# Causal mask of the transposed scores: from identity matmuls on TensorE to GpSimd, with the PV product one round later

## The chip, the cores and the metric

One core of a Trainium2 chip runs the kernel. Its engines work from queues of their own and meet at semaphores: TensorE (PE; its weight loads are shown as PEld), VectorE (DVE), ScalarE (ACT), GpSimd (POOL) and SyncE (SP), which issues most DMAs. The metric is the device time of one execution in microseconds.

## The reference

A transformer layer over 4 batches of 256 tokens, width 512: attention with 32 heads of 16 and 8 key heads, causal; a residual and a layer norm; a quantised gated FFN; a residual and a layer norm. What bears on the change is the attention:

```python
q = (x @ Wq + bq).reshape(b, t, h, hd).transpose(0, 2, 1, 3)
k, v = ...                                   # 8 key heads, each repeated for 4 query heads
scores = jnp.einsum('bhqd,bhkd->bhqk', q, k) * scale
mask = jnp.triu(jnp.full((t, t), -jnp.inf, dtype=scores.dtype), k=1)
attn = jax.nn.softmax(scores + mask, axis=-1)
out = jnp.einsum('bhqk,bhkd->bhqd', attn, v)
out = out.transpose(0, 2, 1, 3).reshape(b, t, d) @ Wo + bo
x = _layernorm(x + out, axis=-1)
```

## The kernel before, in words

The order of the work on every engine is written out by hand. After a start (the QKV projection of the first tiles, with each float split into a high and a low part) comes the attention loop, then the FFN.

The loop (line 586 on TensorE, and the same loop on ScalarE and VectorE) handles 32 steps, one for each batch and key head. A step's work is spread over several rounds i:

- round i: `scores0` and `scores1` compute the scores of step i with queries on the partitions, masked by an identity matmul with `later_keys`; VectorE takes the row maxima (`maxima0`, `maxima1`);
- every fourth round, at i = 4(u+1), `transpose_maxima` turns the maxima of unit u (four steps); VectorE splits them (`split_maxima`) and SyncE writes them by four DMAs into extra rows of QT, so that the transposed scores come out with the maximum already subtracted;
- round s + LAG2 (6): `scores_t(s)` computes the scores again, with keys on the partitions: two matmuls of 512 columns (the first 128 keys against all queries) and two of 256 (the last 128 keys against the last 128 queries). The causal mask is added by three more matmuls, of the bf16 identity with `early_queries`, which holds -1e30 where a query is before the key: two of 256 columns and one of 512 (lines 493, 494, 497). ScalarE takes the exponentials into `probs` (`probabilities`, three pieces; two buffers);
- round s + LAGV (7): `pv(s)` multiplies with the values and a column of ones; ScalarE copies the result to `o_cols`;
- round s + LAGT (8): `transpose_o(s)`; VectorE divides by the sums (`normalise_o`).

In rounds 17 and 18 TensorE also does the QKV projection of tokens 6 and 7 (`qkv_behind`), in 13, 14, 21 and 22 the transposition of the stacked q and k (`stacks_behind`), which ScalarE and VectorE copy to QT and KT (`copy_stacks`, lines 242 to 246). In the round that follows one of these, `scores_t` stands between `scores0` and `scores1` (line 591). Rounds 33 to 38 carry the output projection (`project`), for which GpSimd makes the low part of Wo and adds the output bias to x. ScalarE splits the first two gate-and-up tiles in rounds 30 and 31 (`GU_AT`); GpSimd makes their low parts. ScalarE issues the loads of `wo_raw` and x after the last stack, SyncE the first FFN weights after the maxima of unit 5.

GpSimd's queue before: constants, the low parts of q and k (`stack_lo`) of all eight token tiles, the low part of Wo, x plus bias, then the FFN's low parts.

Of the kernel before, what the change touches and what calls it, by code (L numbers as in the profile page):

```python
# [19 lines left out]
ALU = mybir.AluOpType  # L20
# [8 lines left out]
P = 128  # L29
# [11 lines left out]
def layer(nc, xT, x_tok, w_qkv, b_qkv, w_o, b_o, w_gate_up, w_down, out):  # L41
    D, N = xT.shape
    T = 256
# [17 lines left out]
    LAG2, LAGV, LAGT = 6, 7, 8  # L61
# [4 lines left out]
    with ctx:  # L66
# [14 lines left out]
        early_queries = keep("early_queries", [P, REP, P], BF16)  # L81
# [12 lines left out]
        with ExitStack() as first:  # L94
            sb = in_turn(first)
            o_tok = sb("o_tok", [P, TT, D], F32)
            with ExitStack() as attention:
# [11 lines left out]
                v_ones = sb("v_ones", [P, TT, KV, 2 * HD], F32)  # L109

                probs = sb("probs", [P, 2, 3, REP, P], F32)
                neg_max = sb("neg_max", [P, 2, 2, UH], F32)
                max_rows = sb("max_rows", [UH, 2, 2, T], F32R)
                o_cols = sb("o_cols", [P, 2, T], F32)
                inv_sum = sb("inv_sum", [P, 2, REP], F32)
# [50 lines left out]
        st_done, exp_done, pv_done = sem("st_done"), sem("exp_done"), sem("pv_done")  # L166
# [40 lines left out]
        GU_AT = range(STEPS - 2, STEPS)  # L207
# [97 lines left out]
        def _(pool):  # L305
# [5 lines left out]
            nc.gpsimd.memset(early_queries[:, :, :], 0.0).then_inc(zeroed, 1)  # L311
            pool.wait_ge(zeroed, 4)
# [3 lines left out]
            for m, sign_of_key in ((later_keys, -1), (early_queries, 1)):  # L316
                nc.gpsimd.affine_select(out=m[:, :, :], in_=m[:, :, :], compare_op=ALU.is_ge, fill=MASKED, base=0,
                                        pattern=[[0, REP], [sign_of_key, P]],
                                        channel_multiplier=-sign_of_key).then_inc(consts, 1)
# [6 lines left out]

            pool.wait_ge(consts, 9)
            nc.gpsimd.memset(KT[W4:P, 0, :, :].bitcast(F32), 0.0).then_inc(consts, 1)
            pool.wait_ge(consts, 10)
            nc.gpsimd.memset(KT[0:W4, 1, :, :].bitcast(F32), 0.0).then_inc(consts, 1)  # L330
            pool.wait_ge(consts, 11)
# [12 lines left out]
            for tt in range(TT):  # L344
                stack_lo(tt)
                if tt == TTH - 1:
                    for c in range(C):
                        pool.wait_ge(x_hi, C + 1 + c + 1)
                        nc.gpsimd.tensor_tensor(xl[:, c, :], x_raw[:, c, :], xh[:, c, :].bitcast(F32),
                                                ALU.subtract).then_inc(x2_lo, 1)  # L350
            for c in range(C):
                pool.wait_ge(wo_hi, c + 1)
                nc.gpsimd.tensor_tensor(wol[:, c, :], wo_raw[:, c, :], woh[:, c, :].bitcast(F32),
                                        ALU.subtract).then_inc(wo_lo, 1)
            pool.wait_ge(x1_in, 16)
            pool.wait_ge(bias_in, 32)
            for tt in range(TT):
                nc.gpsimd.tensor_tensor(x1[:, tt, :], x1[:, tt, :], bo_rows[:, :], ALU.add).then_inc(x_bo, 1)

# [23 lines left out]
        def _(pe):  # L383
# [98 lines left out]
            def scores_t(s):  # L482
# [4 lines left out]
                for a in range(2):  # L487
                    if s:
                        pe.wait_ge(exp_done, 3 * (s - 1) + a + 1)
                    elif a == 0:  # L490
                        pe.wait_ge(kv_biased, 6)
                    mm(bank[3 + a][:, :], KT[:, a, g, bh * T:bh * T + P], q, True, False, True)
                    mm(bank[3 + a][:, :].rearrange("p (h c q) -> p h c q", h=2, c=2)[:, :, 0, :], identity_bf[:, :],
                       early_queries[:, 0:2, :], False, True, True).then_inc(st_done, 1)
                if s:
                    pe.wait_ge(exp_done, 3 * s)
                mm(bank[5][:, :], identity_bf[:, :], early_queries[:, :, :].rearrange("p h q -> p (h q)"), True, False, True)
                for a in range(2):
                    last = mm(bank[5][:, a * T:(a + 1) * T], KT[:, a, g, bh * T + P:bh * T + T], q[:, :, P:T], False, a == 1, True)
                last.then_inc(st_done, 1)  # L500

            def pv(s):

                b, g, bh = at(s)
                pe.wait_ge(exp_done, 3 * (s + 1))
# [194 lines left out]
        def _(act):  # L700
# [38 lines left out]
            def probabilities(e):  # L739
                p = probs[:, e % 2]  # L740
                for a in range(3):
                    act.wait_ge(st_done, 3 * e + a + 1)
                    if a == 0 and e >= 2:
                        act.wait_ge(pv_done, e - 1)
# [398 lines left out]
```

## Time and profile before

| what | value |
|---|---|
| median of 3 runs | 378.83 us (378.73 to 379.14) |
| span of the profiled execution, first to last instruction | 376.8 us |
| TensorE busy (records overlap) | 362.8 us, 96% |
| VectorE busy | 221.3 us, 59% |
| ScalarE busy | 173.1 us, 46% |
| GpSimd busy | 87.4 us, 23% |
| mean granted TensorE clock | 0.995 of full |

The median is 2.0 us above the profiled execution's span; that much lies around the first and the last instruction. In the rows below, a timeline row is: start (us from the span's start), duration (us), engine, line, operation, tile written and tiles read, partitions x elements and type, count, and in brackets the idle time of the engine before it and what ended it. Most matmuls have line 385, the helper `mm`; they are told apart by their tiles.

### The profile page before, as it was taken

The page shows a single profiled execution, that of the slowest core. Times are in us where ns is not written, and L with a number is a line of the kernel's source. Part 1 is how long each engine was busy: PE and PEld are TensorE (multiplying, and loading weights), DVE is VectorE, ACT ScalarE, POOL GpSimd, SP SyncE. Part 2 cuts the span into 40 slices and gives each one's busy share as a digit, 9 for nine tenths or more (in the row PEclk, how much of TensorE's full clock was granted, in tenths as well). Part 3 has the DMA queues.
Part 4 walks back from the last instruction along what each step waited for, and adds up shares of the span by engine and source line. Part 5 has one row for each costly group of instructions (what it writes and reads, how often), then busy time and mean ns, then how long its engine had stood idle before and what let it go on. Part 6 is the DMA issues. An engine that isn't in the chain of part 4 may idle for free.

```text
span 376.8 us, 6131 instructions
## 1 busy us (share of the span) xinstructions
PE 362.8 (96%) x2267; PEld 281.0 (75%) x2288; DVE 221.3 (59%) x462; ACT 173.1 (46%) x313; POOL 87.4 (23%) x74
## 2 busy tenths in 40 slices
PE   7998999999999999999999999999999999999993
PEld 4886866677766766667777788888888888888882
DVE  3778676777447685753558755434533543456666
ACT  5567435566345756693443443224343432223332
POOL 9715320000011001594000132244443223000000
PEclk9999999999999999999999999999999999999997
DMA  7500000000000095000000052222012200001012
GB/s 260 201 0 0 2 4 6 0 5 2 5 0 5 0 312 198 6 3 3 2 0 0 2 169 86 83 83 81 26 60 83 83 0 0 2 0 50 36 56 83
DMA packets 8921, 18.82 MB, mean 50 GB/s; under 512 B 960, under 2 KB 2240, under 8 KB 8896
## 3 DMA queue, kind: packets, MB, share of 16 engines
q1 hardware_dynamic: 7328, 15.34, 11.7%
q10 hardware_dynamic: 1568, 3.15, 2.5%
q8 instruction: 16, 0.26, 0.3%
q14 instruction: 9, 0.07, 0.1%
HBM read 16.12 MB, written 2.10 MB: 48 GB/s over the span
## 4 chain that ended last, share of the span: by engine, by line
PE 90%; DVE 4%; DMA 2%; ACT 1%; issue 1%; SPq 1%; DVEq 0%
PE bank L385 80%; PE bank L434 5%; PE bank L523 3%; DMA wqkv_raw<-w_qkv 1%; DMA QT<-max_rows 1%; PE bank L542 1%; PE bank L568 1%; DVE qkv_rows L903 1%; SPq L271 1%; PE bank L479 0%; DVE stats L1091 0%; DVE y L1089 0%; DVE neg_max L925 0%; DVE mag L1037 0%; DVE q_int L1086 0%
## 5 line engine op out<-in xcount | busy, mean ns | idle before, releaser
L385 PE MATMUL bank<-x1T_hi,gate_up_hi 128*128 128x512 f32 x176 | 68.7, 390 | 0.6 <-issue 0.6
L385 PE MATMUL bank<-x1T_hi,gate_up_lo 128*128 128x512 f32 x176 | 68.5, 389 | 0.0
L385 PE MATMUL bank<-x1T_lo,gate_up_hi 128*128 128x512 f32 x176 | 68.5, 389 | 0.0
L751 ACT ACTIVATE probs<-bank 128x512 f32<-128x512 f32 x96 | 50.4, 598 | 38.7 <-PE bank L385 38.6
L1048 DVE TENSOR_TENSOR val<-silu_g,bank 128x512 f32<-128x512 f32 x22 | 15.1, 687 | 60.1 <-PE bank L385 58.1
L385 PE MATMUL bank<-QT,KT 128*128 128x256 f32 (+1 forms) x128 | 44.4, 419 | 0.5 <-DMA QT<-max_rows 0.5
L933 DVE TENSOR_REDUCE neg_max<-bank 128x2 f32<-128x512 f32 x64 | 40.9, 678 | 2.3 <-PE bank L385 2.3
L364 POOL TENSOR_TENSOR gate_up_lo<-gate_up_raw,gate_up_hi 128x1024 fp32r<-128x1024 f32 x11 | 27.2, 2482 | 63.2 <-ACT gate_up_hi L762 63.2
L833 ACT ACTIVATE sign<-val 128x512 bf16<-128x512 f32 x22 | 13.9, 631 | 60.2 <-DVE val L1048 60.2
L385 PE MATMUL bank<-KT,QT 128*128 128x512 f32 (+1 forms) x128 | 39.6, 409 | 1.3 <-DVE qkv_rows L903 1.3
L385 PEld LDWEIGHTS bank<-x1T_hi,gate_up_hi 128*128 128x128 f32 x176 | 33.0, 188 | 7.6 <-issue 1.0
L385 PEld LDWEIGHTS bank<-x1T_hi,gate_up_lo 128*128 128x128 f32 x176 | 33.1, 188 | 6.9
L385 PEld LDWEIGHTS bank<-x1T_lo,gate_up_hi 128*128 128x128 f32 x176 | 33.0, 188 | 6.8
L385 PE MATMUL bank<-w_down_hi,inter_q 128*128 128x512 f32 (+1 forms) x99 | 35.3, 365 | 0.0
L385 PE MATMUL bank<-w_down_lo,inter_q 128*128 128x512 f32 (+1 forms) x99 | 35.2, 365 | 0.0
L337 POOL TENSOR_TENSOR q_stack<-qkv_rows,q_stack 128x512 fp32r<-128x512 f32 x8 | 10.4, 1294 | 80.2 <-ACT q_stack L720 80.2
L385 PE MATMUL bank<-probs,v_ones 128*32 128x128 f32 (+1 forms) x512 | 27.4, 332 | 0.0
L950 DVE RECIPROCAL inv_sum<-bank 128x8 f32<-128x8 f32 x32 | 6.6, 207 | 33.8 <-PE bank L523 33.8
L385 PEld LDWEIGHTS bank<-QT,KT 128*128 128x128 f32 x128 | 24.8, 194 | 2.1 <-DMA QT<-max_rows 0.7
L385 PE MATMUL bank<-later_keys,identity_bf 128*128 128x256 bf16 (+1 forms) x78 | 23.4, 301 | 1.6 <-DVE neg_max L925 1.6
L385 PEld LDWEIGHTS bank<-KT,QT 128*128 128x128 f32 x128 | 22.9, 192 | 2.4 <-DVE neg_max L933 0.7
L385 PE MATMUL bank<-early_queries,identity_bf 128*128 128x256 bf16 (+1 forms) x93 | 24.4, 313 | 0.0
(109 smaller groups left out, 641.6 us busy)
## 6 DMA issues: line engine op xcount, KB each, us to landing
gate_up_raw<-w_gate_up SPq DMA_DIRECT2D x11, 512.0 KB, 3.5
w_down_raw<-w_down SPq DMA_DIRECT2D x11, 256.0 KB, 3.8
x<-x_tok ACTq DMA_DIRECT2D x1, 2048.0 KB, 12.5
out<-y SPq DMA_DIRECT2D x8, 256.0 KB, 2.0
wqkv_raw<-w_qkv SPq DMA_DIRECT2D x4, 384.0 KB, 5.0
xT_raw<-xT SPq DMA_DIRECT2D x1, 1024.0 KB, 4.9
wo_raw<-w_o ACTq DMA_DIRECT2D x1, 1024.0 KB, 5.2
xT_raw<-xT SPq DMA_DIRECT2D x4, 128.0 KB, 5.1
```

What stands on the lines that cost most here:

```text
L271: sp.dma_start(QT[row:row + 1, 2 * g0:2 * g0 + UH // 2, cols].bitcast(F32), max_rows[j:UH:2, u % 2, r, :].bitcast(F32)).then_inc(max_in, 16)
L337: nc.gpsimd.tensor_tensor(q_stack[:, par, :, 2 * HD:EXTRA].bitcast(F32R), q, q_stack[:, par, :, 0:HD], ALU.subtract).then_inc(q_lo, 1)
L364: nc.gpsimd.tensor_tensor(gul[:, slot], gu_raw[:, slot], guh[:, slot].bitcast(F32), ALU.subtract).then_inc(gu_lo, 1)
L385: return nc.tensor.matmul(out, lhsT, rhs, start=start, stop=stop, skip_group_check=shared)
L434: last = nc.tensor.transpose(bank[ring(tt)[j % 3]][:, k * P:(k + 1) * P], src, identity[:, :])
L523: last = nc.tensor.transpose(bank[7][:, qt * P:(qt + 1) * P], o_cols[:, s % 2, qt * P:(qt + 1) * P], identity[:, :])
L542: last = nc.tensor.transpose(bank[ot_bank(tt)][:, c * P:(c + 1) * P], o_tok[:, tt, c * P:(c + 1) * P], identity[:, :])
L751: nc.scalar.activation(dst, src, ACT.Exp, scale=SCALE).then_inc(exp_done, 1)
L833: nc.scalar.activation(sign[:, k % 2, :], val[:, k % 2, :], ACT.Sign).then_inc(sign_done, 1)
L933: nc.vector.tensor_reduce(neg_max[:, u, 1, REP * v + 2 * a:REP * v + 2 * a + 2], bank[1 + a][:, :].rearrange("p (h k) -> p h k", h=2), AX. ...
L950: nc.vector.reciprocal(inv_sum[:, :, :], o[:, :, :, HD]).then_inc(sum_inv, 1)
L1048: nc.vector.tensor_tensor(val[:, k % 2, :], silu_g[:, k % 2, :], bank[2 * k + 1][:, :], ALU.mult).then_inc(val_done, 1)
```

## The change

The three mask matmuls of `scores_t` and the tile `early_queries` go. ScalarE exponentiates the unmasked transposed scores, and GpSimd zeroes, in place, the entries of `probs` whose query is before the key: one `affine_select` of 128 x 1024 floats for each step (`mask_probs`), which waits for the step's three exponentials and raises the new semaphore `masked`. `pv` waits for that instead of for the exponentials. `probs` gets a third buffer, `pv` runs two rounds after `scores_t` instead of one (LAGV 8), `transpose_o` and `normalise_o` one round later with it (LAGT 9), so the loop has 41 rounds instead of 40. GpSimd's queue becomes a loop of its own: in each round the mask, then `stack_lo`, the low part of Wo or x plus bias where they fall. ScalarE's split of the first two gate-and-up tiles moves from rounds 30 and 31 to 38 and 39. The masks of `scores0` and `scores1` stay.

```diff
-    LAG2, LAGV, LAGT = 6, 7, 8
+    LAG2, LAGV, LAGT = 6, 8, 9
...
-                probs = sb("probs", [P, 2, 3, REP, P], F32)
+                probs = sb("probs", [P, 3, 3, REP, P], F32)
...
-        GU_AT = range(STEPS - 2, STEPS)
+        GU_AT = range(STEPS + LAG2, STEPS + LAG2 + 2)
+        BO_AT = STEPS - 2
...
-            nc.gpsimd.memset(early_queries[:, :, :], 0.0).then_inc(zeroed, 1)
-            pool.wait_ge(zeroed, 4)
+            pool.wait_ge(zeroed, 3)
-            for m, sign_of_key in ((later_keys, -1), (early_queries, 1)):
...
-            for tt in range(TT):
-                stack_lo(tt)
-                if tt == TTH - 1:
-                    for c in range(C):
-                        pool.wait_ge(x_hi, C + 1 + c + 1)
-                        nc.gpsimd.tensor_tensor(xl[:, c, :], x_raw[:, c, :], xh[:, c, :].bitcast(F32),
-                                                ALU.subtract).then_inc(x2_lo, 1)
-            for c in range(C):
+            def mask_probs(e):
+                pool.wait_ge(exp_done, 3 * (e + 1))
+                diagonal = probs[:, e % 3, 0:2].rearrange("p k h q -> p (k h) q")
+                nc.gpsimd.affine_select(out=diagonal, in_=diagonal, compare_op=ALU.is_ge, fill=0.0, base=0,
+                                        pattern=[[0, 2 * REP], [1, P]], channel_multiplier=-1).then_inc(masked, 1)
+
+            def wo_lo_part(c):
                 pool.wait_ge(wo_hi, c + 1)
                 nc.gpsimd.tensor_tensor(wol[:, c, :], wo_raw[:, c, :], woh[:, c, :].bitcast(F32),
                                         ALU.subtract).then_inc(wo_lo, 1)
-            pool.wait_ge(x1_in, 16)
-            pool.wait_ge(bias_in, 32)
-            for tt in range(TT):
+
+            def x_plus_bo(tt):
+                if tt == 0:
+                    pool.wait_ge(x1_in, 16)
+                    pool.wait_ge(bias_in, 32)
                 nc.gpsimd.tensor_tensor(x1[:, tt, :], x1[:, tt, :], bo_rows[:, :], ALU.add).then_inc(x_bo, 1)
+
+            for tt in range(TTH):
+                stack_lo(tt)
+            for c in range(C):
+                pool.wait_ge(x_hi, C + 1 + c + 1)
+                nc.gpsimd.tensor_tensor(xl[:, c, :], x_raw[:, c, :], xh[:, c, :].bitcast(F32),
+                                        ALU.subtract).then_inc(x2_lo, 1)
+            for i in range(STEPS + LAG2):
+                if i >= LAG2:
+                    mask_probs(i - LAG2)
+                if i in qkv_behind:
+                    stack_lo(qkv_behind[i])
+                if i in WO_AT:
+                    wo_lo_part(i - WO_AT[0])
+                if 0 <= i - BO_AT < TT:
+                    x_plus_bo(i - BO_AT)


             def gate_up_lo(t, slot):
...
                         pe.wait_ge(exp_done, 3 * (s - 1) + a + 1)
                     elif a == 0:
                         pe.wait_ge(kv_biased, 6)
-                    mm(bank[3 + a][:, :], KT[:, a, g, bh * T:bh * T + P], q, True, False, True)
-                    mm(bank[3 + a][:, :].rearrange("p (h c q) -> p h c q", h=2, c=2)[:, :, 0, :], identity_bf[:, :],
-                       early_queries[:, 0:2, :], False, True, True).then_inc(st_done, 1)
+                    mm(bank[3 + a][:, :], KT[:, a, g, bh * T:bh * T + P], q, True, True, True).then_inc(st_done, 1)
                 if s:
                     pe.wait_ge(exp_done, 3 * s)
-                mm(bank[5][:, :], identity_bf[:, :], early_queries[:, :, :].rearrange("p h q -> p (h q)"), True, False, True)
                 for a in range(2):
-                    last = mm(bank[5][:, a * T:(a + 1) * T], KT[:, a, g, bh * T + P:bh * T + T], q[:, :, P:T], False, a == 1, True)
+                    last = mm(bank[5][:, a * T:(a + 1) * T], KT[:, a, g, bh * T + P:bh * T + T], q[:, :, P:T], a == 0, a == 1, True)
                 last.then_inc(st_done, 1)

             def pv(s):

                 b, g, bh = at(s)
-                pe.wait_ge(exp_done, 3 * (s + 1))
+                pe.wait_ge(masked, s + 1)
                 if s:
                     pe.wait_ge(o_out, s)
                 for j in range(REP):
-                    mm(bank[6][32 * j:32 * j + 32, 0:T], v_ones[:, 2 * b, g, :], probs[:, s % 2, 0:3:2, j, :], True, False, True)
+                    mm(bank[6][32 * j:32 * j + 32, 0:T], v_ones[:, 2 * b, g, :], probs[:, s % 3, 0:3:2, j, :], True, False, True)
                 for j in range(REP):
-                    last = mm(bank[6][32 * j:32 * j + 32, P:T], v_ones[:, 2 * b + 1, g, :], probs[:, s % 2, 1, j, :],
+                    last = mm(bank[6][32 * j:32 * j + 32, P:T], v_ones[:, 2 * b + 1, g, :], probs[:, s % 3, 1, j, :],
                               False, True, True)
                 last.then_inc(pv_done, 1)

...
                 nc.scalar.copy(oh[:, tt % 2].rearrange("p c q -> p (c q)"), bank[ot_bank(tt)][:, :]).then_inc(ot_hi, 1)

             def probabilities(e):
-                p = probs[:, e % 2]
+                p = probs[:, e % 3]
                 for a in range(3):
                     act.wait_ge(st_done, 3 * e + a + 1)
-                    if a == 0 and e >= 2:
-                        act.wait_ge(pv_done, e - 1)
+                    if a == 0 and e >= 3:
+                        act.wait_ge(pv_done, e - 2)
                     if a < 2:
                         dst = p[:, 0:3:2, a:REP:2, :].rearrange("p c h q -> p h c q")
                         src = bank[3 + a][:, :].rearrange("p (h c q) -> p h c q", h=2, c=2)
```

## Rows read from the trace of the kernel before

**Rows 1.** The chain that ended last, in order of time: start us, us, what.

```profile
68.40 3.12 PE bank L385 x30
71.52 0.37 PE bank L523 x2
...
139.41 4.51 DMA QT<-max_rows
```

**Rows 2.** Four rounds: length, busy PE, PEld, DVE, ACT, POOL; clock, DMA share, GB/s.

```profile
61.41:75.60 14.19, 14.19 (x130) 9.37 (x131) 10.10 (x22) 7.79 (x17) 0.00 (x0) 1.00 0.01 3
```

**Rows 3.** Timeline of TensorE, the transposed scores of one round.

```profile
69.32 0.48 PE L385 MATMUL bank<-QT,KT 128*128 128x512 f32 x1
69.64 0.28 PE L385 MATMUL bank<-early_queries,identity_bf 128*128 128x256 bf16 x1
69.68 0.48 PE L385 MATMUL bank<-QT,KT 128*128 128x512 f32 x1
70.00 0.50 PE L385 MATMUL bank<-early_queries,identity_bf 128*128 128x256 bf16 x2
70.15 0.58 PE L385 MATMUL bank<-QT,KT 128*128 128x256 f32 x2
```

**Rows 4.** Timeline of TensorE inside a QKV projection.

```profile
99.07 0.28 PE L385 MATMUL bank<-wqkv_hi,xT_hi 128*128 128x256 f32 x1
...
99.19 0.27 PE L385 MATMUL bank<-wqkv_lo,xT_hi 128*128 128x256 f32 x1
99.19 0.19 PEld L385 LDWEIGHTS bank<-wqkv_hi,xT_lo 128*128 128x128 f32 x1
```

**Rows 5.** Timeline of round 14, VectorE's second KT copy and scores1.

```profile
82.10 0.69 DVE L246 CAST KT<-bank 64x512 fp32r<-64x512 f32 x1
...
82.47 0.58 PE L385 MATMUL bank<-QT,KT 128*128 128x256 f32 x2
...
83.05 0.47 PE L385 MATMUL bank<-KT,QT 128*128 128x512 f32 x1
```

**Rows 6.** Timelines of units 1 and 5: issues of the maxima, first use.

```profile
60.00 2.67 SPq L271 DMA_DIRECT2D QT<-max_rows  x4
...
65.82 0.48 PE L385 MATMUL bank<-QT,KT 128*128 128x512 f32 x1
...
137.37 2.67 SPq L271 DMA_DIRECT2D QT<-max_rows  x4
...
143.96 0.51 PE L385 MATMUL bank<-QT,KT 128*128 128x512 f32 x1 [0.53 <-DMA QT<-max_rows]
```

**Rows 7.** Busy time in quarter microseconds, unit 1's fourth DMA; columns as above.

```profile
63.25:63.50 0.25, 0.25 (x4) 0.23 (x2) 0.25 (x1) 0.25 (x2) 0.00 (x0) 1.00 0.14 33
```

**Rows 8.** Groups by line on GpSimd, whole span, shapes kept apart.

```profile
L364 POOL TENSOR_TENSOR gate_up_lo<-gate_up_raw,gate_up_hi 128x1024 fp32r<-128x1024 f32 x11 | 27.2, 2482 | 63.2 <-ACT gate_up_hi L762 63.2
...
L317 POOL TENSOR_SCALAR_AFFINE_SELECT early_queries<-early_queries 128x512 bf16<-128x512 bf16 x1 | 0.6, 634 | 0.0
...
L314 POOL TENSOR_SCALAR_AFFINE_SELECT identity_bf<-identity_bf 128x128 bf16<-128x128 bf16 x1 | 0.3, 292 | 0.0
```

**Rows 9.** Groups by line on GpSimd from 152 to 165 us.

```profile
L358 POOL TENSOR_TENSOR x<-x,bo_rows 128x512 f32<-128x512 f32 x5 | 6.3, 1292 | 0.0
```

**Rows 10.** Timelines of TensorE and ScalarE, the last rounds of the loop.

```profile
194.72 0.86 PE L385 MATMUL bank<-probs,v_ones 128*32 128x256 f32 x16
...
195.64 0.37 ACT L757 COPY o_cols<-bank 128x256 f32<-128x256 f32 x1 [1.39 <-PE bank L385]
...
198.54 0.60 PE L568 MATMUL bank<-identity,x 128*128 128x128 f32 x4
...
200.08 1.06 PE L542 MATMUL bank<-identity,o_tok 128*128 128x128 f32 x8 [0.28 <-DVE o_tok L952]
```

**Rows 11.** Groups by line on VectorE, 61 to 68 us, then 152 to 165.

```profile
L933 DVE TENSOR_REDUCE neg_max<-bank 128x2 f32<-128x512 f32 x5 | 3.2, 677 | 0.0
...
L933 DVE TENSOR_REDUCE neg_max<-bank 128x2 f32<-128x512 f32 x8 | 5.1, 677 | 0.0
```

More of the change, by code:

```diff
@@ L80, in layer @@
         later_keys = keep("later_keys", [P, REP, P], BF16)
-        early_queries = keep("early_queries", [P, REP, P], BF16)
         bo_rows = keep("bo_rows", [P, D], F32)
@@ L109, in layer @@
                 v_ones = sb("v_ones", [P, TT, KV, 2 * HD], F32)
-                probs = sb("probs", [P, 2, 3, REP, P], F32)
+                o_cols = sb("o_cols", [P, 2, T], F32)
+                inv_sum = sb("inv_sum", [P, 2, REP], F32)
+                probs = sb("probs", [P, 3, 3, REP, P], F32)
                 neg_max = sb("neg_max", [P, 2, 2, UH], F32)
                 max_rows = sb("max_rows", [UH, 2, 2, T], F32R)
-                o_cols = sb("o_cols", [P, 2, T], F32)
-                inv_sum = sb("inv_sum", [P, 2, REP], F32)
                 w_raw = sb("wqkv_raw", [P, C, QKV], F32)
@@ L164, in layer @@
         max_t, max_hi, max_lo = sem("max_t"), sem("max_hi"), sem("max_lo")
-        st_done, exp_done, pv_done = sem("st_done"), sem("exp_done"), sem("pv_done")
+        st_done, exp_done, masked, pv_done = sem("st_done"), sem("exp_done"), sem("masked"), sem("pv_done")
         o_out, o_t, sum_inv, o_norm = sem("o_out"), sem("o_t"), sem("sum_inv"), sem("o_norm")
@@ L315, in _ @@
                                         pattern=[[-1, P]], channel_multiplier=1).then_inc(consts, 1)
-            for m, sign_of_key in ((later_keys, -1), (early_queries, 1)):
-                nc.gpsimd.affine_select(out=m[:, :, :], in_=m[:, :, :], compare_op=ALU.is_ge, fill=MASKED, base=0,
-                                        pattern=[[0, REP], [sign_of_key, P]],
-                                        channel_multiplier=-sign_of_key).then_inc(consts, 1)
+            nc.gpsimd.affine_select(out=later_keys[:, :, :], in_=later_keys[:, :, :], compare_op=ALU.is_ge, fill=MASKED,
+                                    base=0, pattern=[[0, REP], [-1, P]], channel_multiplier=1).then_inc(consts, 1)
             nc.gpsimd.memset(q_stack[:, :, :, EXTRA:W4], 0.0).then_inc(consts, 1)
@@ L325, in _ @@
             nc.gpsimd.memset(v_ones[:, :, :, HD:2 * HD], 1.0).then_inc(consts, 1)
+            pool.wait_ge(consts, 8)
+            nc.gpsimd.memset(KT[W4:P, 0, :, :].bitcast(F32), 0.0).then_inc(consts, 1)
             pool.wait_ge(consts, 9)
-            nc.gpsimd.memset(KT[W4:P, 0, :, :].bitcast(F32), 0.0).then_inc(consts, 1)
+            nc.gpsimd.memset(KT[0:W4, 1, :, :].bitcast(F32), 0.0).then_inc(consts, 1)
             pool.wait_ge(consts, 10)
-            nc.gpsimd.memset(KT[0:W4, 1, :, :].bitcast(F32), 0.0).then_inc(consts, 1)
-            pool.wait_ge(consts, 11)
             def stack_lo(tt):
@@ L577, in _ @@
             qkv(2)
-            pe.wait_ge(consts, 11)
+            pe.wait_ge(consts, 10)
             pe.wait_ge(q_biased, 1)
@@ L716, in stack_hi @@
                 else:
-                    act.wait_ge(consts, 11)
+                    act.wait_ge(consts, 10)
                 act.wait_ge(q_biased, tt + 1)
@@ L914, in copy_stacks @@
                 if tt == 0:
-                    dve.wait_ge(consts, 11)
+                    dve.wait_ge(consts, 10)
                 for j in copied_by(tt)[1]:
```

## The prediction, made before the changed kernel was run

> **What bounds the kernel now.** I read the page's table of busy times first, then the chain of waits, then the timeline of one attention round, engine by engine, and last the places where TensorE stands still. The busy table puts TensorE far ahead of the others, but matmuls overlap in the records, so a busy share alone proves nothing. The chain of waits does: from about 53 us to 198 us it is almost nothing but TensorE, and a plain round of the attention loop is two pieces, 3.12 us of matmuls and 0.37 us of transposes, 3.49 us together [rows 1]. Over four whole rounds (14.19 us) TensorE has work for all of it at a granted clock of 1.00, while VectorE is busy for 10.10 us, ScalarE for 7.79 us and GpSimd not at all [rows 2]. So in a plain round whatever leaves TensorE's stream shortens the kernel, as long as nothing else is within reach. The FFN part behind 215 us is not touched.
>
> **What a mask costs on TensorE.** A record's start is when the matmul is taken up, so I count from end to end (start plus duration) [rows 3]. The first transposed score of 512 columns ends at 69.80, its mask at 69.92, the second score at 70.16, its mask and the full mask together at 70.50, the pair of 256-column scores behind them at 70.73. The masks add 0.12 and 0.34 us: 0.46 us a round. The scores themselves stay. Would the pair of 256-column matmuls slow down once the full mask no longer runs while their weights load? In a QKV projection 256-column float matmuls follow each other at 0.12 us although each loads weights for 0.19 us [rows 4]; the pair here takes 0.23 us, the same. I take no loss. 32 rounds have these masks: 32 x 0.46 = 14.7 us at most.
>
> **Where a round can't use it.** Two kinds of round are held by something else.
> In the rounds that follow a transposition of the q and k stacks (four: 14, 15, 22, 23) the order is scores0, transposed scores, scores1, and scores1 waits for VectorE's second KT copy. There the pair of 256-column scores ends at 83.05, the next matmul (512 columns, 0.24 us of streaming by rows 3) at 83.52, so TensorE already stood for 0.23 us; the copy ended at 82.79 [rows 5]. Shorter transposed scores only lengthen that stand. Saving taken: 0 (bounds 0 and 0.46 each). Loss against the full sum: 4 x 0.46 = 1.84 us.
> The maxima go from VectorE by DMA into QT, and the transposed scores two rounds later wait for them. For unit 5 (round 26) TensorE already stood 0.53 us for the DMA [rows 6], which landed 4.51 us after its last issue [rows 1], beside the loads of wo_raw and x1. Two rounds of transposed scores lie between issue and use, so 2 x 0.46 = 0.92 us of the saving turn into a longer stand there.
> For the units without such traffic: unit 1 was issued from 60.00 on and used at 65.82, 5.82 us later, with no stand [rows 6]; the bytes of its fourth DMA moved between 63.25 and 63.50 [rows 7]. So the landing takes between 3.5 and 5.8 us from the first issue. The room shrinks to 5.82 - 0.92 = 4.9 us in unit 6, and to 4.5 us in unit 1, because round 8 also loses its output transposition of 0.37 us [rows 1] to the longer lag. I take the landing near its lower end, since the bytes had moved by 3.5, so no new stand.
>
> **What is added.** GpSimd gets one affine_select of 128x1024 floats a round. Rows of the same operation: 292 ns at 128 columns, 634 ns at 512, so 0.89 ns a column and about 1.09 us at 1024 (an estimate); from above, the two-operand subtraction of 128x1024 takes 2.48 us [rows 8]. GpSimd is idle in a plain round [rows 2], and a new round lasts 3.49 - 0.46 = 3.03 us. In rounds 26 to 37 it also carries one wo_lo or x-plus-bias piece, 1.29 us [rows 9]: 2.4 us, still less. PV of a step comes two rounds after its scores, so the mask has over a round to end in; the new wait of PV, and the transpositions and scores queued behind it, cost 0. Should the mask take its upper end, the two pieces make 3.8 us for six rounds, late by 0.75 us more each round, some 4.5 us against a slack of about 3 us that the longer rounds with a projection (from 33 on) give back: about 1.5 us. The stack_lo pieces now stand behind masks, but the mask of that round only waits for exponentials that ScalarE does before the cast stack_lo itself waits for: 0.
> The third probs buffer keeps ScalarE's condition (PV one round before) as it was. VectorE's 10.10 us in four rounds fit 14.19 - 4 x 0.46 = 12.35 us. The constants lose a memset and an affine_select off the chain: 0.
>
> **The end.** The lag puts PV and the transposition of the outputs one round later; the first round of each falls away at the front, so TensorE's work is the same. But PV of the last step (0.8 us of the stream) now stands behind project(5) instead of ahead of it [rows 10]. Before, the last copy of o_cols was hidden behind the projection; now transpose_x1(0) waits for PV's end and a copy of 0.37 us [rows 10], which starts while the output transposition before it runs. Before, the path from the first x1 transposition (198.54) to the first of the last output tiles (200.08) took 1.54 us [rows 10]; laid out by hand with the same durations the new one is about 0.2 us longer beside the moved PV. Bounds: 0 and 0.8 (the moved PV paid once more in full). The casts of gate_up_hi move behind rounds 38 and 39, where ScalarE otherwise waits for PV; their low parts take GpSimd 2.48 us each [rows 8], and the first gate_up comes only after two projections of 12 matmuls of 512 columns, 24 x 0.24 = 5.8 us: 0. One of the casts stands in front of the square root and delays the first normalised x1; PV of the last step covers it.
>
> **Sum.** 14.7 - 1.84 - 0.92 - 0.2 = 11.7 us. Span 376.8 - 11.7 = 365.1 us; the runs shown have a median of 378.83, 2.0 us more than the profiled span, so 367.1 us.
>
> **Rivals.**
> 1. The weight loads come out from under the masks. If the 256-column pair then runs at the 0.19 us of a load [rows 4] instead of 0.12, a round saves 0.46 - 0.14 = 0.32 us, and 26 x 0.32 - 0.2 = 8.1 us: 370.7 us. Against it stands the 0.12 us spacing of the same rows. The Trainium skill (TensorE: Matmul & The Clock Gate, Back-to-back issue gap) says that the spacing of load-and-matmul pairs is set by both, and gives 81 ns at 128 columns and 131 ns at 512; a line through the two, an estimate, makes the three masks 0.33 us instead of 0.46. The trace disagrees: the 512-column matmul behind a mask ends 0.24 us after it [rows 3].
> 2. The path of the maxima becomes a wait in each unit that has no stacks or QKV in between. If it lands 6.54 us after its first issue, as in unit 5 (137.37 to 143.91) [rows 1, 6], unit 6 stands 6.54 - 4.9 = 1.6 us and unit 1 6.54 - 4.5 = 2.0 us: 3.6 us lost, 370.7 us. Against it: unit 1 landed within 5.82 us without the bulk loads.
> 3. All is saved: the copies and the DMA move along, 14.7 - 0.2 us, 364.3 us. Against it stand the two places above.
> 4. Slower: GpSimd's mask keeps VectorE out of SBUF for as long as it runs. VectorE then needs 10.10 + 4 x 1.09 = 14.5 us for four rounds, more than TensorE's 14.19, and at 2.48 us a mask 20.0 us. It decides from (14.19 - 10.10) / 4 = 1.02 us a mask on. At 1.09 us each of some seven units grows by 0.3 us, with 0.2 at the end 2.3 us: 381.1 us. Against it: VectorE's reductions take 677 ns with GpSimd idle and 677 ns with GpSimd running two-operand pieces [rows 9, 11]. The Trainium skill (SBUF — State Buffer, Who interferes with whom) states such an exclusive lock for VectorE instructions with two SBUF operands or in certain modes and excepts this reduction; the trace agrees.
> 5. The masks were free: their streaming fills gaps that stay. Then 379.0 us. Against it: TensorE's records leave no gap in four rounds.
>
> **How the numbers follow.** Forecast 0.62, rival 1 0.12, rival 2 0.12, rival 3 0.07, rival 4 0.04, rival 5 0.03. About 0.2% (0.8 us) is what a measurement here can tell from no change. Cases of the first four are faster (0.93), rival 5 is the same (0.03), rival 4 slower (0.04). The range runs from rival 3's 364.3 to just past rival 2's price, 371.3, and leaves out rivals 4 and 5 and the sum of both losses.
>
> **What would show it.** A plain round of about 3.03 us in the chain; transposed scores without bf16 records, ending 0.46 us sooner; the mask near 1.1 us on GpSimd, done before PV in every round; a stand of about 0.7 us ahead of scores1 in rounds 14, 15, 22 and 23, of about 1.4 us in round 26 and none in rounds 10 and 30; the path from x1's first transposition to gate_up as before but for 0.2 us. Plain rounds above 3.2 us, or VectorE's reductions above 0.7 us, would make the prediction wrong.

## The result and the profile after

Four executions of the changed kernel have a median of 369.12 us (368.05 to 370.08), four of the kernel before beside them 378.99 us: a ratio of 0.9738 (95% interval 0.9716 to 0.9759). The kernel is faster, by 9.9 us; 367.1 us was predicted, in a range of 364.3 to 371.3. The profiled execution took 369.57 us, its span is 367.8 us: 9.0 us shorter than before, where the sum said 11.7. The study asks where the other 2.7 us are.

The page of the kernel after first: its span, the busy table, and the groups of the mask and of one of VectorE's reductions (busy us, mean ns of one, idle time ahead and what ended it).

```profile
span 367.8 us, 5989 instructions
...
PE 350.1 (95%) x2192; PEld 275.1 (75%) x2192; DVE 222.8 (61%) x462; ACT 171.0 (47%) x313; POOL 121.3 (33%) x104
...
L344 POOL TENSOR_SCALAR_AFFINE_SELECT probs<-probs 128x1024 f32<-128x1024 f32 x32 | 35.0, 1092 | 66.0 <-ACT probs L762 65.8
...
L944 DVE TENSOR_REDUCE neg_max<-bank 128x2 f32<-128x512 f32 x64 | 40.9, 678 | 1.4 <-PE bank L399 1.4
```

TensorE lost 12.7 us of busy time and GpSimd gained 33.9; a mask takes 1.09 us, as estimated from [rows 8], and the reductions still take 0.68 us, as in [rows 11]. Now the chain of waits of the kernel after (start, us, what), which answers to [rows 1]: a plain round, the maxima of unit 5, and a piece at the end of the attention part that the chain of before did not have.

```profile
61.76 2.65 PE bank L399 x27
64.41 0.37 PE bank L534 x2
...
131.59 4.70 DMA QT<-max_rows
136.34 2.34 PE bank L399 x20
...
184.34 3.60 PE bank L399 x28
...
189.96 2.04 DVE x L990
```

A plain round is 2.65 + 0.37 = 3.02 us instead of 3.49: the masks' 0.46 us, all of it. TensorE's list of waits (us in total, times, longest) has a wait in the four stack rounds that the list of before does not have:

```profile
PE bank L399 <- DVE KT L246: 1.8, 4, 0.5
```

The timeline of TensorE in the kernel after shows the places where it stands: a stack round (it answers to [rows 5]), round 26 (to [rows 6]) and the end (to [rows 10]).

```profile
78.03 0.47 PE L399 MATMUL bank<-KT,QT 128*128 128x512 f32 x1 [0.46 <-DVE KT L246]
...
136.34 0.98 PE L399 MATMUL bank<-QT,KT 128*128 128x512 f32 x4 [1.65 <-DMA QT<-max_rows]
137.24 1.43 PE L399 MATMUL bank<-probs,v_ones 128*32 128x256 f32 x16
...
188.48 0.63 PE L579 MATMUL bank<-identity,x 128*128 128x128 f32 x4 [0.22 <-ACT o_cols L768]
...
192.04 1.11 PE L579 MATMUL bank<-identity,x 128*128 128x128 f32 x8 [0.88 <-DVE x L990]
```

Two things there were not in the prediction. Behind the stand of round 26, PV takes 1.43 us instead of 0.86 [rows 10]. What goes with it stands in the windows of the kernel after (stretch, length, busy PE, PEld, DVE, ACT, POOL; granted clock, DMA share, GB/s): TensorE, which had stood for 1.65 us, goes from full clock (2.4 GHz) to half of it (1.2 GHz) one microsecond after it starts again, and has it back at 141.2.

```profile
136.30:137.30 1.00, 0.96 (x8) 0.73 (x12) 0.00 (x0) 0.42 (x1) 0.00 (x0) 1.00 1.02 404
137.30:138.00 0.70, 0.70 (x10) 0.32 (x12) 0.00 (x0) 0.70 (x3) 0.00 (x0) 0.56 1.02 398
138.00:140.60 2.60, 2.60 (x20) 1.75 (x12) 0.91 (x3) 1.34 (x3) 2.00 (x2) 0.50 0.17 68
140.60:141.20 0.60, 0.60 (x4) 0.40 (x4) 0.60 (x2) 0.00 (x0) 0.37 (x1) 0.84 0.00 0
141.20:144.00 2.80, 2.80 (x30) 1.87 (x29) 1.79 (x5) 2.35 (x5) 0.87 (x1) 1.00 0.00 0
```

And the transposition of x1 waits 0.88 us for a normalisation on VectorE. The timeline of VectorE and GpSimd shows why: the low part of a gate-and-up tile runs on GpSimd from 189.36 to 191.71, and of two normalisations that follow each other there the first starts at 189.87 and ends only at about 192.0, 0.3 us after GpSimd is through.

```profile
189.36 2.35 POOL L378 TENSOR_TENSOR gate_up_lo<-gate_up_raw,gate_up_hi 128x1024 fp32r<-128x1024 f32 x1 [1.53 <-ACT gate_up_hi L773]
...
189.87 2.57 DVE L990 TENSOR_SCALAR x<-x,mean_var,rstd 128x512 f32<-128x512 f32 x2
```

The view of that source line (shortest, median and longest of one, ns) has the eight normalisations in one row: the median is 0.54 us, the longest 2.1. (By the timeline another, at 187.21 beside the end of the first low part, takes 0.90 us; nothing waits for it.)

```profile
L990 DVE TENSOR_SCALAR x<-x,mean_var,rstd x8: 534/538/2117, 187.2 to 202.5; 128x512 f32<-128x512 f32 x8
```

### The profile page after: what moved, and what is told of

It reads as the page before. It is cut to its first block, busy times and chain, and to the rows that moved or that the text cites. A ratio compares the mean times of both kernels' runs of the same rounds, so it can differ in the third digit from the quotient of the medians.

```text
span 367.8 us, 5989 instructions
## 1 busy us (share of the span) xinstructions
PE 350.1 (95%) x2192; PEld 275.1 (75%) x2192; DVE 222.8 (61%) x462; ACT 171.0 (47%) x313; POOL 121.3 (33%) x104
## 3 DMA queue, kind: packets, MB, share of 16 engines
q1 hardware_dynamic: 7328, 15.34, 11.9%
## 4 chain that ended last, share of the span: by engine, by line
PE 88%; DVE 6%; DMA 2%; ACT 1%; issue 1%; SPq 1%; DVEq 0%
PE bank L399 78%; PE bank L448 5%; PE bank L534 3%; DMA QT<-max_rows 1%; DVE KT L246 1%; PE bank L579 1%; DVE KT L245 1%; DMA wqkv_raw<-w_qkv 1%; PE bank L553 1%; DVE qkv_rows L914 1%; DVE x L990 1%; PE bank L493 1%; SPq L271 1%; DVE stats L1102 0%; DVE y L1100 0%
## 5 line engine op out<-in xcount | busy, mean ns | idle before, releaser
L344 POOL TENSOR_SCALAR_AFFINE_SELECT probs<-probs 128x1024 f32<-128x1024 f32 x32 | 35.0, 1092 | 66.0 <-ACT probs L762 65.8
L399 PE MATMUL bank<-KT,QT 128*128 128x512 f32 (+1 forms) x128 | 40.7, 418 | 1.8 <-DVE KT L246 1.8
L399 PE MATMUL bank<-later_keys,identity_bf 128*128 128x256 bf16 (+1 forms) x96 | 30.7, 320 | 2.8 <-DVE neg_max L936 1.6
L399 PE MATMUL bank<-QT,KT 128*128 128x256 f32 (+1 forms) x128 | 29.2, 350 | 1.6 <-DMA QT<-max_rows 1.6
L399 PEld LDWEIGHTS bank<-QT,KT 128*128 128x128 f32 x128 | 22.1, 190 | 4.9 <-DMA QT<-max_rows 1.8
L399 PE MATMUL bank<-wqkv_hi,xT_hi 128*128 128x512 f32 x64 | 22.2, 346 | 1.1 <-DVE xT_lo L898 1.1
L936 DVE TENSOR_REDUCE neg_max<-bank 128x4 f32<-128x512 f32 x32 | 22.0, 688 | 1.1 <-PE bank L399 0.7
```

Of the source, the lines that this page charges most:

```text
L344: nc.gpsimd.affine_select(out=diagonal, in_=diagonal, compare_op=ALU.is_ge, fill=0.0, base=0, pattern=[[0, 2 * REP], [1, P]], channel_mult ...
L399: return nc.tensor.matmul(out, lhsT, rhs, start=start, stop=stop, skip_group_check=shared)
L936: nc.vector.tensor_reduce(neg_max[:, u, 0, REP * v:REP * (v + 1)], bank[0][:, :].rearrange("p (h k) -> p h k", h=REP), AX.X, ALU.max, nega ...
```

## The experiments

My theory after the comparison: the 0.46 us a round are TensorE's masks and nothing else; GpSimd's mask is free; of the 2.7 us that are missing, some 1.6 are the lower clock, 0.9 the moved low parts of the gate-and-up tiles, 0.2 the longer stand. The rivals: a part of the gain comes from the later PV; the mask costs something in each round; the end loses its time to the longer lag and not to the moved casts. Each experiment is an edit of the changed kernel. Ratios are to the kernel before on the same chip (its medians there: 379.34, 379.0 and 379.29 us in the three groups of runs).

**The changed kernel once more.** No edit; five executions and a new profile, to have a base for the others.

> The changed kernel itself once more, with a profile of its own. If TensorE's fall to the lower clock behind the stand of round 26 belongs to every execution, this profile shows it again (a granted clock near 0.5 for some 3 us) and the median is 369 us. If it comes only in some executions, as the other profiles with stands of 1.42 to 1.54 us and a clock of 1.00 suggest, the runs lie between 368 us (without) and 370 us (with), and this profile may show either.

Median 368.5 us (367.89 to 368.54), ratio 0.9711 (0.9697 to 0.9726). The stand in round 26 is 1.40 us here, PV behind it takes its 0.86 us, and the granted clock is 1.00 from 126 to 200 us. So the fall of the clock does not belong to every execution. From 137 to 138 us the DMAs move 395 GB/s here and 398 GB/s in the first profile, so the loads are not what made PV slow there. One thing more differs between executions: by the chains, TensorE's transposition of the first stacks, ahead of the loop, starts at 19.18 us in the changed kernel's first profile, at 19.86 here and at 20.52 in the latest of the profiles below (19.35 before). Differences of some tenths between single executions therefore say nothing of an edit. The timeline of TensorE:

```profile
136.73 0.96 PE L399 MATMUL bank<-QT,KT 128*128 128x512 f32 x4 [1.40 <-DMA QT<-max_rows]
137.62 0.86 PE L399 MATMUL bank<-probs,v_ones 128*32 128x256 f32 x16
```

**GpSimd's mask left out.** GpSimd zeroes nothing, and PV waits for the exponentials.

```diff
-                pe.wait_ge(masked, s + 1)
+                pe.wait_ge(exp_done, 3 * (s + 1))
...
-                if i >= LAG2:
-                    mask_probs(i - LAG2)
```

> GpSimd's masking of probs is left out and PV waits for the exponentials instead (the causal mask of the second pass is therefore missing); lag, buffers and queues stay as in the changed kernel. If the mask is hidden, as the prediction's 'cost 0' says, the time is that of the changed kernel: 368 to 370 us, plain rounds 3.02 us, VectorE's reductions 0.68 us. If the mask costs something in each round after all (VectorE held out of SBUF, PV waiting), at 0.05 us a round and more it is 1.6 us and more below: under 367.5.

Median 368.53 us (368.37 to 368.87), ratio 0.9724 (0.9708 to 0.974), the same as with the mask. A plain round of its chain is as long as with the mask:

```profile
65.58 2.66 PE bank L397 x27
```

The mask is hidden: 35 us of GpSimd's time cost nothing that these runs can tell.

**The mask two and three times over.** The same affine_select once or twice more for each step, each waiting for the one ahead of it. The edit for two masks (for three, range(2) and 2 * e):

```diff
+                for m in range(1):
+                    nc.gpsimd.affine_select(out=diagonal, in_=diagonal, ...).then_inc(again, 1)
+                    pool.wait_ge(again, 1 * e + m + 1)
```

> GpSimd masks each step twice (2.2 us instead of 1.09). A round of 3.02 us still covers that; the eight rounds that carry another 1.29 us run over by 0.45 us each, 3.6 us, against some 3 us between the end of the first mask and its PV. The prediction's step for a mask at its upper end says about 1.5 us at 2.48 us a mask; at 2.2 us 0 to 1 us: 369 to 370.2 us. If GpSimd's second pass were felt by VectorE or by PV in each round, 32 x 0.1 us and more: above 372.

> GpSimd masks each step three times over (3.3 us a step instead of 1.09). If GpSimd is only covered by the length of a round (3.02 us), PV now waits for it: the backlog grows 0.3 us a plain round, 1.6 us in the eight rounds that also carry a piece of Wo or of x plus bias, and the stacks and projections give some 3 us each back; some 5 to 12 us in all, 374 to 381 us, with stands of TensorE released by the mask. If there is more cover than a round (the extra work hides as the first mask did): 368 to 370 us.

Twice: 369.88 us (368.91 to 370.95), ratio 0.9761 (0.9741 to 0.978), 1.4 us above the base, with runs spread over 2 us. In the profiled execution, the fastest of them at 368.91 us, TensorE waits for GpSimd's mask in one place, among the rounds that also carry the 1.29 us pieces (twelve of them, 26 to 37; the two expectations count eight):

```profile
158.07 0.86 PE L404 MATMUL bank<-probs,v_ones 128*32 128x256 f32 x16 [0.90 <-POOL probs L349]
```

Three times: 380.42 us in one execution. GpSimd needs 3.36 us a step there (the mask of the next step starts 3.36 us after that of the step before), and the list of waits of TensorE (us in total, times, longest) has:

```profile
PE bank L404 <- POOL probs L349: 9.6, 9, 2.3
```

The timeline of TensorE shows it in plain rounds already (0.53 and 0.28 us) and up to 2.29 us beside the pieces. The waits for the mask are 9.6 of the 11.9 us above the base; a part of the rest is a lower clock, 0.51 from 168.5 to 172.0 us.

```profile
62.33 0.86 PE L404 MATMUL bank<-probs,v_ones 128*32 128x256 f32 x16 [0.53 <-POOL probs L349]
...
65.69 0.86 PE L404 MATMUL bank<-probs,v_ones 128*32 128x256 f32 x16 [0.28 <-POOL probs L349]
...
163.29 0.86 PE L404 MATMUL bank<-probs,v_ones 128*32 128x256 f32 x16 [2.29 <-POOL probs L349]
```

So the cover is what the prediction took it for: a round's length (3.02 us), plus the slack of the later PV. The one mask uses a third of it.

**The identity masks back on TensorE**, beside GpSimd's mask, the third buffer and the later PV.

```diff
+                    mm(bank[3 + a]...[:, :, 0, :], identity_bf[:, :], early_queries[:, 0:2, :], False, True, True).then_inc(st_done, 1)
...
+                mm(bank[5][:, :], identity_bf[:, :], early_queries[:, :, :]..., True, False, True)
```

> The three mask matmuls of the transposed scores are put back on TensorE; GpSimd's mask, the third buffer and the later PV stay. If what the change brings is TensorE's 0.46 us a round alone, plain rounds are 3.49 us again, the stand in round 26 is 0.5 us, and the time is that of the kernel before plus the end's own 0.2 and the 0.9 us of the slowed normalisations: 380 us (379.3 to 380.7). If a part of the gain came from the later PV (a wait for ScalarE that the old order hid), the time stays under 378.

Median 380.26 us (380.14 to 381.24), ratio 1.0042 (1.0028 to 1.0056). Its chain has the old round:

```profile
67.48 3.12 PE bank L403 x30
```

and its timeline the old stand in round 26, and the new one at the end:

```profile
143.03 0.50 PE L403 MATMUL bank<-QT,KT 128*128 128x512 f32 x1 [0.51 <-DMA QT<-max_rows]
...
202.74 1.12 PE L586 MATMUL bank<-identity,x 128*128 128x128 f32 x8 [0.88 <-DVE x L997]
```

The whole gain is TensorE's masks: between this kernel and the base lie (1.0042 - 0.9711) x 379 = 12.5 us, where the sum's terms for them make 14.7 - 1.84 - 0.92 = 11.9. What is left of the change makes the kernel slower by 1.6 us (1.1 to 2.1), where 1.1 was expected; the end, below, has 1.4 of it. The later PV brings nothing by itself.

**The end: GpSimd's low parts later, or ScalarE's casts earlier.** Two edits with one aim, that no low part runs beside the normalisations of the first four tiles.

```diff
+            pool.wait_ge(x1_done, TTH)
             for split_lo in (gate_up_lo, down_lo):
```

> The changed kernel with one wait more: GpSimd starts the first gate_up_lo only after the first four normalisations of x1; ScalarE's casts stay in rounds 38 and 39. Theory (the subtraction on GpSimd and the normalisation on VectorE, both from and to SBUF, exclude each other, which stretched two normalisations from 0.99 to 2.57 us and let TensorE stand 0.88 us): the normalisations take 0.5 us each, TensorE's stand goes, about 368.2 us. Rival (the casts on ScalarE delay the end): no change, 369.1 us.

```diff
-        GU_AT = range(STEPS + LAG2, STEPS + LAG2 + 2)
+        GU_AT = range(STEPS + 2, STEPS + 4)
```

> The changed kernel with the casts of the first two gate-and-up tiles in rounds 34 and 35 instead of 38 and 39 (30 and 31, as before, would write over the maxima's rows), so that GpSimd's two subtractions end before the normalisations. Theory and its rival both expect the normalisations at 0.5 us and TensorE's stand of 0.88 us gone: 368.0 to 368.3 us; the theory expects no more than in the run with the added wait, the rival (casts) expects the whole gain only here.

Low parts later: 368.05 us (367.05 to 369.69), ratio 0.971 (0.9685 to 0.9736); casts in rounds 34 and 35: 367.58 us (367.1 to 368.2), ratio 0.9693 (0.9677 to 0.9709). The first median says little, its runs are spread over 2.6 us; the profiles say more. The groups of VectorE's normalisation, first with the low parts later, then with the casts earlier (mean ns behind the busy time; 780 in the changed kernel, 541 before):

```profile
L991 DVE TENSOR_SCALAR x<-x,mean_var,rstd 128x512 f32<-128x512 f32 x8 | 4.0, 540 | 0.1
```

```profile
L990 DVE TENSOR_SCALAR x<-x,mean_var,rstd 128x512 f32<-128x512 f32 x8 | 4.3, 582 | 0.1
```

(The 582 is one normalisation of 0.87 us at 185.52, beside the second low part, which ends at 186.11; nothing waits for it.) What the overlap costs is read from the chain, between the start of the last projection's piece of the loop and the piece behind the x1 transpositions. The base:

```profile
183.13 3.60 PE bank L399 x28
...
188.75 2.05 DVE x L990
...
191.95 9.80 PE bank L399 x42
```

With the casts earlier:

```profile
182.94 0.37 PE bank L534 x2
183.31 3.60 PE bank L399 x28
...
191.20 9.79 PE bank L399 x42
```

8.82 us against 7.89 us: 0.93 us. With the low parts later it is 7.88 us. All three kernels have the longer lag, and with the low parts later ScalarE's casts stay where they were: the 0.93 us belong to the low part that runs beside the normalisations, not to the lag or the casts.

The lag has a cost of its own at the end, which the same chains show. In the kernel before:

```profile
195.58 0.37 PE bank L523 x2
195.95 2.76 PE bank L385 x12
...
202.20 9.77 PE bank L385 x42
```

From the output transposition to the piece behind the x1 transpositions it is 6.62 us there, and 8.26 us with the casts earlier (182.94 to 191.20). Of the 1.64 us more, the moved PV is 3.60 - 2.76 = 0.84 us and one more output transposition 0.37 us, and for both a round fell away at the front. Some 0.4 us are left.

**Round 26: the stand filled, the load of x later, the stand longer.** In the first edit TensorE multiplies zeros seven times into the free bank ahead of the wait; in the second ScalarE issues the load of x in round 26 instead of 22; in the third SyncE issues the first FFN weights ahead of unit 5's maxima.

```diff
+        FILL = 7
...
+                if i == STEPS - 6:
+                    pe.wait_ge(o_out, i - LAGV)
+                    for _ in range(FILL):
+                        mm(bank[6][:, :], zeros[:, 0:P], zeros[:, :], True, True, True)
```

> The changed kernel with 7 extra matmuls of zeros (bank 6, free there) in round 26 ahead of the wait for the maxima's DMA; the DMA and what waits for it stay. Theory (the stand of 1.65 us lowers TensorE's granted clock to 0.50 for the 3.5 us behind it, which costs some 1.7 us): the clock stays at 1.00 in rounds 26 and 27, PV there takes 0.86 us again instead of 1.43, and the time falls by 1.7 us, 369.1 to about 367.4 us. Rival (PV and the matmuls behind it are slow because the loads crowd them or because they wait for data, not through the stand): records as slow as before, 369.1 us or the added matmuls' time on top.

```diff
+        X1_AT = STEPS - 6
...
-                        act.dma_start(x1[:, :, :], x_tok...).then_inc(x1_in, 16)
+                if i == X1_AT:
+                    act.dma_start(x1[:, :, :], x_tok...).then_inc(x1_in, 16)
```

> The changed kernel with the load of x (2 MB) issued by ScalarE in round 26 instead of after the last stack (round 22). Theory: the maxima's DMA of unit 5 lands within 4.9 us of its first issue, so the stand of 1.65 us goes and with it the low clock behind it, 1.7 us: about 365.8 us. Rival (the low rate has another cause): 1.65 us alone, 367.5 us. Rival (the weights issued by SyncE right behind the maxima are what slows them): the stand stays, 369.1 us.

```diff
-            for u in range(STEPS // UNIT - 2):
+            for u in range(STEPS // UNIT - 3):
                 maxima(u)
             sp.wait_ge(stack_t, TR * TT)
+            sp.wait_ge(max_lo, STEPS // UNIT - 2)
+            sp.wait_ge(max_hi, STEPS // UNIT - 2)
...
-            for u in range(STEPS // UNIT - 2, STEPS // UNIT):
+            for u in range(STEPS // UNIT - 3, STEPS // UNIT):
                 maxima(u)
```

> SyncE issues the first FFN weights ahead of unit 5's maxima instead of behind them, so the maxima start 2.1 us later and stand behind 1.5 MB more. The stand in round 26 is 3.7 us or more instead of 1.65. If such stands bring the clock down, this profile shows about 0.5 behind it, and the time is the changed kernel's 369 us + 2.1 + some 1 us: 371.5 us or more. If the fall in the changed kernel's profile had another cause, the clock stays at 1.00 and the time is 370.5 us.

Filled: 368.4 us (368.02 to 368.99), ratio 0.9715 (0.9701 to 0.9729). The 1.7 us expected don't come. It is the same as the base, whose profile has no stretch at the lower clock either, so the run does not show whether filling keeps the clock up; of the stand itself filling gains nothing. The windows of this kernel: where the changed kernel had a clock of 0.50, this one has 1.00:

```profile
138.00:140.60 2.60, 2.60 (x27) 1.83 (x22) 1.97 (x5) 1.93 (x6) 1.99 (x2) 1.00 0.22 85
```

The load of x later: 367.18 us (366.43 to 368.35), ratio 0.9682 (0.9662 to 0.9702). The stand in round 26 is gone, which shows that the load of x made the maxima late; the weights that SyncE issues right behind them, the rival, are still there. But the maxima of unit 6 are now issued (from 142.27) while the 2 MB of x (issued at 136.62) still move, and half of the stand is back in round 30, as its timeline shows:

```profile
148.08 0.97 PE L400 MATMUL bank<-QT,KT 128*128 128x512 f32 x4 [0.68 <-DMA QT<-max_rows]
```

The stand longer: 375.0 us (374.8 to 375.52), ratio 0.9891 (0.9874 to 0.9908), 6.5 us above the base. I had expected 3.7 us or more of stand and 371.5 us or more; the stand became 5.32 us, since the maxima, issued some 2 us later, now also take 6.45 us from the last issue to the landing instead of 4.45 in the base. The timeline and the windows:

```profile
140.47 1.65 PE L401 MATMUL bank<-QT,KT 128*128 128x512 f32 x4 [5.32 <-DMA QT<-max_rows]
142.05 1.51 PE L401 MATMUL bank<-probs,v_ones 128*32 128x256 f32 x16
```

```profile
140.47:145.90 5.43, 5.43 (x27) 3.43 (x28) 1.33 (x4) 2.47 (x5) 2.37 (x2) 0.50 0.00 0
```

5.32 - 1.40 = 3.9 us of the 6.5 are the longer wait. The clock fell while TensorE still stood, in the last 1.5 us of the stand. The rest is the lower clock: the two rounds from 140.47 to 148.12 take 7.65 us, in the base (136.73 to 141.71) 4.98 us, so 2.7 us more. A wait of TensorE is paid for twice here.

**PV ahead of scores1 in rounds 15 and 23**, into the stand for VectorE's second copy of KT.

```diff
+        PV_FIRST = (2 * KV - 1, 3 * KV - 1)
...
+                    if i in PV_FIRST:
+                        pv(i - LAGV)
                     scores1(i)
...
-                if LAGV <= i < STEPS + LAGV:
+                if LAGV <= i < STEPS + LAGV and i not in PV_FIRST:
```

> One move alone: in rounds 15 and 23 PV goes ahead of scores1, into the stand of some 0.6 us in which TensorE waits for VectorE's second copy of KT. If the stand is what keeps the masks' saving from these rounds, two stands go: 1.2 us, 368 us. If the later scores1 then delays VectorE's maxima and the time goes into another wait: 369 us, as the changed kernel.

369.43 us (368.43 to 370.49), ratio 0.9731 (0.9711 to 0.975), 0.9 us above the base: the 1.2 us don't come. The timeline of TensorE and its weight loads: the stand is filled, but scores1 starts behind PV, VectorE's maxima start later, and in the next round a weight load waits for them. And in this profile too the clock fell behind the stand of round 26 (PV 1.50 us).

```profile
84.97 0.86 PE L400 MATMUL bank<-probs,v_ones 128*32 128x256 f32 x16
85.75 0.50 PE L400 MATMUL bank<-KT,QT 128*128 128x512 f32 x1
...
87.76 0.19 PEld L400 LDWEIGHTS bank<-KT,QT 128*128 128x128 f32 x1 [0.16 <-DVE neg_max L947]
...
137.30 0.96 PE L400 MATMUL bank<-QT,KT 128*128 128x512 f32 x4 [1.82 <-DMA QT<-max_rows]
138.19 1.50 PE L400 MATMUL bank<-probs,v_ones 128*32 128x256 f32 x16
```

From the transposition of the k stack of round 14 to PV of round 16 it is 6.25 us (83.16 to 89.41) instead of 6.47 (81.85 to 88.32) in the changed kernel: 0.2 us of the 0.6. VectorE's two copies, three reductions and the pieces of the output sit close behind the stand; in these rounds VectorE is almost as tight as TensorE (in the changed kernel it is busy for 10.7 us of the 13.0 from 77 to 90 us, TensorE for 12.1).

**Four moves together**: the casts in rounds 34 and 35, the load of x in round 26, the first FFN weights behind unit 6's maxima, PV ahead of scores1 in rounds 15 and 23. The part of the edit not shown above:

```diff
-            for u in range(STEPS // UNIT - 2):
+            for u in range(STEPS // UNIT - 1):
                 maxima(u)
...
-            for u in range(STEPS // UNIT - 2, STEPS // UNIT):
+            for u in range(STEPS // UNIT - 1, STEPS // UNIT):
                 maxima(u)
```

> Four moves together: ScalarE's two gate-and-up casts in rounds 34 and 35; the load of x in round 26 (behind the maxima of unit 5) and the first FFN weights behind the maxima of unit 6 instead of unit 5; PV ahead of scores1 in rounds 15 and 23, where TensorE stands for VectorE's copy. By the theory (a stand of 1.65 us in round 26, at times followed by 1.6 us lost to the lower clock; 0.9 us of slowed normalisations; two stands of 0.6 us) the changed kernel's 369.1 us lose 1.6 + 0.9 + 1.2 us and some of the clock's: 364.5 to 365.5 us, with no stand for the maxima in rounds 26 and 30. Rival: the stand moves again, to unit 6 or to the gate-and-up casts waiting for weights that land later: 366 to 367.5 us.

365.36 us (364.98 to 365.44), ratio 0.9637 (0.9621 to 0.9653): faster than both kernels, by 13.6 us against before. In its timeline the transposed scores stand for no DMA in rounds 26 and 30, and the two normalisations take 0.99 us again:

```profile
134.70 0.94 PE L401 MATMUL bank<-QT,KT 128*128 128x512 f32 x4
...
147.02 0.94 PE L401 MATMUL bank<-QT,KT 128*128 128x512 f32 x4
...
186.64 0.99 DVE L995 TENSOR_SCALAR x<-x,mean_var,rstd 128x512 f32<-128x512 f32 x2
```

Against the base, (0.9711 - 0.9637) x 379 = 2.8 us: 1.4 of the stand, 0.9 of the normalisations, twice 0.2 of the stack rounds make 2.7.

## Why the prediction was right, and where its sum was short

- **The masks, 0.46 us a round: right.** A plain round is 3.02 us. The kernel with both masks shows that nothing else brings the gain.
- **No saving in the four stack rounds: right**, and for the reason given: scores1 stands for the second KT copy in all four (1.8 us by the list of waits of the kernel after, 0.46 each, where the list of before has no such wait). Counted from end to end, as the prediction counts, the stand is 0.69 us against the 0.7 said. From the output transposition of round 13 to that of round 15 it is 12.23 us in both kernels.
- **Unit 5's DMA, a stand of about 1.4 us: right in size** (1.65, then 1.40), incomplete in consequence. The prediction treats a stand as its own length. In the profiled execution the clock fell behind it, and rounds 26 and 27 (136.34 to 142.91) took 6.57 us instead of 4.98: 1.6 us that no term of the sum had.
- **No stand in rounds 10 and 30: right.** Rival 2 is out for this kernel. A stand in round 30 came only when the load of x was moved to round 26, beside unit 6's maxima.
- **The mask on GpSimd, 1.09 us and hidden: right.** For a mask at its upper end of 2.48 us the prediction said 1.5 us; with two masks (2.2 us) the one wait for GpSimd was 0.90 us, and the median 1.4 us above the base, in runs spread over 2 us.
- **0.2 us at the end: somewhat short.** The wait for the copy of o_cols that it names is there (0.22 us), but the whole path at the end is some 0.4 us longer beside the moved PV, within the bounds of 0 and 0.8.
- **The moved casts, "and the first gate_up comes only after two projections [...]: 0": the step that failed**, by 0.93 us. The kernels in which no low part runs beside these normalisations get them back. It asked when the low parts are needed and not what runs beside them. The low parts read and write SBUF for 2.4 us on GpSimd, and where they now fall VectorE normalises from SBUF to SBUF. Rival 4 had the mechanism, one engine keeping the other out of SBUF, but looked for it between the mask and the reductions, where it is not: the reductions take 678 ns beside 1092 ns masks. The Trainium skill (SBUF — State Buffer, Who interferes with whom) names tensor_scalar among the VectorE operations that can, in their two-port modes, contend with GpSimd, and says that whichever starts first holds the other out for its whole instruction; the trace agrees here (538 ns alone, 2117 ns behind a low part that had started 0.5 us earlier).

So 11.7 us of the sum became 9.0 in the first profile: 1.6 us of lower clock, 0.9 us of normalisations and 0.2 us of a longer stand make the 2.7. That it comes out to the tenth is luck: the end's other 0.2 us are not in it, and the start before the loop was 0.2 us shorter than before. In the second series, with no fall of the clock in its profile, (1 - 0.9711) x 379.3 = 11.0 us were gained, close to the sum less the 0.93 us (10.8). The median of the first four executions lies between; how many of them had the fall is not shown, only the profiled one is seen.

## What to carry to other kernels

Work that leaves the bounding engine is worth its end-to-end spacing in the stream, round by round, less the rounds whose end something else sets: list those waits one by one; here these terms held to a microsecond (11.9 against 12.5 us). When an edit moves work of an engine with much idle time, ask what runs beside it at the new place, above all VectorE operations from SBUF to SBUF beside GpSimd, and not only when its result is due. A small transfer on which the bounding engine waits should be issued ahead of bulk loads, and one stand that goes may come back a unit later.

## What the runs showed of the hardware

- TensorE's granted clock fell to half around stands in round 26 of 1.65, 1.82 and 5.32 us, in one execution each (in the longest one during the stand), and stayed at 1.00 behind stands of 1.40 (the base), 1.42 (low parts later), 1.46 (two masks), 1.49 (mask left out), 1.54 (casts earlier) and 1.61 us (three masks) at the same place. In the changed kernel's profile it was back 4 us later (137.3 to 141.2); the cost was 1.6 us there and 2.7 us behind the longest stand. The length of a stand does not decide by itself: with three masks the clock stayed at 1.00 behind the stand of 2.29 us that ends at 163.29, and fell to half 0.6 us after the next one, of 2.25 us, which ends at 167.89. What decides was not tested further.
- The four small DMAs of unit 5 land 4.7 us after the last issue beside the load of x (chain of the kernel after, 4.45 us in the base's), and 6.45 us when the FFN weights went ahead of them on SyncE's own queue; the stand grew by 3.9 us, though they were issued only about 2 us later.
